# Embedding lookups: 18 slots of 128 rows copied one row at a time instead of 16, in straight code, and VectorE alone on the first half of the last step

**Trace summary.** One profiled execution on the slowest core, in us unless ns is written; L12 is line 12 of the kernel. 1 busy time (PEld: TensorE's weight loads), 2 busy tenths in 40 slices (PEclk: granted clock), 3 DMA queues, 4 the chain that ended last, 5 costly groups with the idle time before them and its releaser, 6 DMA issues.

```text
span 531.9 us, 12271 instructions
## 1 busy us (share of the span) xinstructions
PE 306.4 (58%) x3370; PEld 225.8 (42%) x3370; DVE 246.0 (46%) x375; ACT 13.8 (3%) x23; POOL 379.8 (71%) x406
## 2 busy tenths in 40 slices
PE   2899983764361742745437254376246444577676
PEld 1333332753261522635227142365126342476666
DVE  5435766654463434654246342366346532532230
ACT  1000000000000000000000000000000000021211
POOL 5777777777777777777777777777777777777700
PEclk9987897685567756677567775579558775689586
DMA  7354424444344433444344443444334443333300
GB/s 210 29 28 30 27 30 28 30 30 30 28 30 28 29 28 28 30 29 28 29 27 28 28 28 29 30 28 28 29 28 28 28 28 28 26 27 29 27 7 1
DMA packets 19968, 16.88 MB, mean 32 GB/s; under 512 B 11683, under 2 KB 12972, under 8 KB 19897
## 3 DMA queue, kind: packets, MB, share of 16 engines
q0 software_dynamic: 12800, 13.13, 31.3%
q1 hardware_dynamic: 4378, 2.68, 4.6%
q10 hardware_dynamic: 2732, 0.51, 3.5%
HBM read 16.28 MB, written 0.01 MB: 31 GB/s over the span
## 4 chain that ended last, share of the span: by engine, by line
POOL 57%; issue 23%; PE 10%; DMA 5%; DVE 2%; ACT 1%; POOLq 0%; DVEq 0%; ACTq 0%
POOL rows L307 57%; DMA rows<-in_emb,idx_step 5%; PE ps_t L446 2%; PE ps_t L477 1%; PE ps_turn L381 1%; PE ps_gram L419 1%; PE ps_feat L446 1%; PE ps_gram L397 1%; DVE vecs_mv L702 1%; DMA idx_raw<-in_idx 1%; PE ps_t L440 0%; PE ps_feat L429 0%; DVE gram_s L712 0%; PE ps_feat L440 0%; DVE gram_s L714 0%
## 5 line engine op out<-in xcount | busy, mean ns | idle before, releaser
L307 POOL DMA_INDIRECT rows<-in_emb,idx_step x400 | 378.2, 946 | 125.4 <-issue 125.1
L365 PE MATMUL ps_turn<-ident,rows 128*128 128x128 f32 x182 | 41.9, 374 | 149.2 <-DMA rows<-in_emb,idx_step 140.6
L702 DVE COPY vecs_st<-ps_turn 128x512 f32<-128x512 f32 (+1 forms) x49 | 47.0, 959 | 120.2 <-PE ps_turn L365 119.8
L365 PEld LDWEIGHTS ps_turn<-ident,rows 128*128 128x128 f32 x182 | 28.1, 188 | 164.5 <-issue 156.9
L702 DVE COPY vecs_mv<-ps_turn 64x512 f32<-64x512 f32 (+1 forms) x98 | 96.2, 982 | 0.7
L397 PE MATMUL ps_gram<-vecs_mv,vecs_st 128*32 128x54 f32 x1792 | 40.1, 272 | 33.1 <-DVE vecs_mv L702 20.1
L397 PEld LDWEIGHTS ps_gram<-vecs_mv,vecs_st 128*32 128x32 f32 x1792 | 36.7, 155 | 38.0 <-DVE vecs_mv L702 22.9
L477 PE MATMUL ps_t<-wt_sb,ht_t 128*128 128x256 f32 x128 | 50.5, 563 | 0.0
L712 DVE STREAM_TRANSPOSE gram_s<-ps_gram 128x864 f32<-128x864 f32 x16 | 17.3, 1083 | 51.4 <-PE ps_gram L397 38.4
L477 PEld LDWEIGHTS ps_t<-wt_sb,ht_t 128*128 128x128 f32 x128 | 34.7, 284 | 14.5 <-issue 7.8
L446 PE MATMUL ps_t<-feat_t,wt_sb 117*128 117x128 f32 x192 | 37.3, 348 | 0.6 <-ACT feat_t L587 0.6
(11 more groups left out here) (57 smaller groups left out, 218.4 us busy)
## 6 DMA issues: line engine op xcount, KB each, us to landing
fetched<-in_emb SPq DMA_DIRECT2D x1024, 0.2 KB
fetched<-in_emb ACTq DMA_DIRECT2D x1024, 0.2 KB
rows<-in_emb,idx_step POOLq DMA_INDIRECT x400, 3.6
wt_sb<-in_wt SPq DMA_DIRECT2D x1, 1024.0 KB
wb_sb<-in_wb SPq DMA_DIRECT2D x1, 512.0 KB
wt_sb<-in_wt SPq DMA_DIRECT2D x1, 512.0 KB
idx_raw<-in_idx SPq DMA_DIRECT2D x1, 175.0 KB, 3.2
wt_sb<-in_wt ACTq DMA_DIRECT2D x1, 128.0 KB
```

Of the source, the lines that this page charges most:

```text
L307: nc.gpsimd.indirect_dma_start(rows[:, t, h * DIM:(h + 1) * DIM], None, emb_rows, bass.IndirectOffsetOnAxis(idx_step[:, c:c + 1], 0)).then ...
L365: turned = nc.tensor.transpose(ps_turn[r % 2][:, j, :], rows[:, first + j, :], ident[:, :])
L702: moved = nc.vector.tensor_copy(to, source)
```

**Starting point.**

- time, median of three runs: 532.4 us (532.31 to 533.27)
- time of the profiled execution: 533.93 us
- span of its trace: 531.9 us
- GpSimd (POOL) busy: 379.8 us (71%)
- TensorE (PE) busy: 306.4 us (58%)
- VectorE (DVE) busy: 246.0 us (46%)
- ScalarE (ACT) busy: 13.8 us (3%)
- mean granted TensorE clock, of full speed: 0.711
- chain that ended last: POOL 57%, issue 23%, PE 10%, DMA 5%, DVE 2%, ACT 1%

**Task.**

```python
x = relu(dense @ Wb0 + bb0)              # 13 -> 512
x = relu(x @ Wb1 + bb1)                  # 512 -> 256
d = relu(x @ Wb2 + bb2)                  # 256 -> 64
sp = emb[arange(26)[None, :], sparse_idx]            # (2048, 26, 64)
T = concatenate([sp, d[:, None, :]], axis=1)         # (2048, 27, 64)
Z = einsum('bnd,bmd->bnm', T, T)
inter = Z[:, li, lj]                     # 351 pairs below the diagonal
h = concatenate([d, inter], axis=1)      # 415
h = relu(h @ Wt0 + bt0)                  # 415 -> 512
h = relu(h @ Wt1 + bt1)                  # 512 -> 256
return sigmoid(h @ Wt2 + bt2).reshape(-1)
```

**Change tried.** Two more slots are taken from GpSimd: table 24 of the second half, in steps 5 and 7. So GpSimd issues 398 indirect DMAs. The 18 slots that are copied row by row are each halved: 64 rows by SyncE's queue, 64 by ScalarE's, so each queue issues 1152 row copies instead of 1024. Even steps have two such slots, steps 1 and 3 two, steps 5 and 7 three. The loops over steps of SyncE, ScalarE and VectorE become straight code, as do steps 4 to 6 of GpSimd. In the last step the first half's move of table 25 and the second half's moves are separate, the second half's last two runs are now tables 22 to 25 and then 20 and 21, and all that ScalarE did for the first half (four spreads, the placing of `d`, two relus, the copy of `d`) is done by VectorE.

```diff
-FETCHED = TABLES - 1
-GATHERED = [min(n, FETCHED - t) for t, n in RUNS]
+GATHERS = TABLES - 1
+GATHERED = [min(n, GATHERS - t) for t, n in RUNS]
+LANDED = [32 * n for n in GATHERED[:NR - 1]] + [16]
+
+
+LAST_RUNS = [RUNS, RUNS[:NR - 2] + [(TABLES - 4, 4), (TABLES - 6, 2)]]
+LAST_BY = ["dve"] * NR + ["dve" if k % 2 else "act" for k in range(NR, 2 * NR)]
+LAST_GATHERED = [GATHERED, [n for _, n in RUNS[:NR - 2]] + [2, 2]]
 
 HEAD = 4
 HEAD_COLS = 2 * RUNS[HEAD][0]
-STEP_COLS = 2 * FETCHED
+STEP_COLS = 2 * GATHERS
...
-PARTS = 4
-PART = P // PARTS
+PART = 32
+PAIRS = STEPS // 2
+
+
+FETCH_SLOTS = ((TABLES - 1, 0, 0), (TABLES - 1, 0, 1), (TABLES - 1, 1, 0), (TABLES - 1, 1, 1), (TABLES - 2, 1, 1))
+EVEN_SLOTS, ODD_SLOTS = (0, 1), (2, 3, 4)
+SLOT_PLACE = (0, 4, 8, 12, 32)
+FETCH_PARTS = SLOT_PLACE[-1] + 4
+EXTRA_FROM = 2
+EXTRA_STEPS = tuple(2 * k + 1 for k in range(EXTRA_FROM, PAIRS))
...
-        def load_places(engine, h, q, i):
-
+        def load_places(engine, queue, slot, part, k):
+
+            p = SLOT_PLACE[slot] + 2 * queue + part
             _, places = nc.values_load_multi_w_load_instructions(
-                fetch_at[h * PARTS + q:h * PARTS + q + 1, bass.ds(i * PART, PART)], engines=(engine,),
+                fetch_at[p:p + 1, k * PART:(k + 1) * PART], engines=(engine,),
                 min_val=0, max_val=(TABLES * VOCAB - 1) * ROW_BYTES,
                 skip_runtime_bounds_check_because="the indices were clamped to their table on the chip")
             return places
 
-        def landing(side, h, p):
-            return fetched[p:p + 1, side, h * DIM:(h + 1) * DIM].bitcast(U8)
+        def landing(slot, p):
+
+            to, first = ((fetched_even, 0), (fetched_even, 1), (fetched_odd, 1), (fetched_odd, 2), (fetched_odd, 0))[slot]
+            return to[p:p + 1, first * DIM:(first + 1) * DIM].bitcast(U8)
...
-            sp.wait_ge(fetch_done, 4)
-            with sp.Fori(0, STEPS // 2) as k:
-                for side in range(2):
-
-                    sp.wait_ge(fetched_moved, k * 2 + (side + 1))
-                    for q in range(PARTS):
-                        places = load_places(mybir.EngineType.SP, 0, q, k * 2 + side)
-                        for j in range(PART):
-                            sp.dma_start(landing(side, 0, q * PART + j), emb_bytes[bass.ds(places[j], ROW_BYTES)])\
-                                .then_inc(fetch_landed[0][side][q // 2], 16)
+            sp.wait_ge(fetch_done, 5)
+            def fetch(slot, k):
+                for part in range(2):
+                    places = load_places(mybir.EngineType.SP, 0, slot, part, k)
+                    for j in range(PART):
+                        sp.dma_start(landing(slot, part * PART + j),
+                                    emb_bytes[bass.ds(places[j], ROW_BYTES)]).then_inc(fetch_landed[slot][0], 16)
+
+            for k in range(PAIRS):
+
+                sp.wait_ge(fetched_moved, k * 2 + 1)
+                for slot in EVEN_SLOTS:
+                    fetch(slot, k)
+
+                sp.wait_ge(fetched_moved, k * 2 + 2)
+                for slot in ODD_SLOTS if k >= EXTRA_FROM else ODD_SLOTS[:2]:
+                    fetch(slot, k)
...
-            with pool.Fori(0, STEPS - 1) as i:
+            def step(i, extra):
                 for staged, lo, hi in parts:
                     begin(i, staged, hi)
                     for r in range(lo, hi):
                         first = RUNS[r][0]
                         for t in range(first, first + GATHERED[r]):
                             for h in range(2):
-                                gather(t, h, rows_landed[r])
+                                if (t, h) != (TABLES - 2, 1):
+                                    gather(t, h, rows_landed[r])
+                                elif not extra:
+                                    gather(t, h, other_gathered)
+
+            with pool.Fori(0, 2 * EXTRA_FROM) as i:
+                step(i, False)
+            for i in range(2 * EXTRA_FROM, STEPS - 1):
+                step(i, i in EXTRA_STEPS)
 
             for h in range(2):
                 for staged, lo, hi in parts:
                     if h == 0:
                         begin(STEPS - 1, staged, hi)
                     for r in range(lo, hi):
-                        first = RUNS[r][0]
-                        for t in range(first, first + GATHERED[r]):
+                        first = LAST_RUNS[h][r][0]
+                        for t in range(first, first + LAST_GATHERED[h][r]):
                             gather(t, h, rows_landed_last[h][r])
...
             def turn(i, r):
 
                 first, n = RUNS[r]
-                pe.wait_ge(rows_landed[r], (i + 1) * (32 * GATHERED[r]))
+                pe.wait_ge(rows_landed[r], (i + 1) * LANDED[r])
                 if r == NR - 1:
                     pe.wait_ge(fetched_moved, i + 3)
...
             def turn_last(h, r):
 
-                first, n = RUNS[r]
+                first, n = LAST_RUNS[h][r]
                 k = h * NR + r
-                pe.wait_ge(rows_landed_last[h][r], 16 * GATHERED[r])
-                if r == NR - 1:
-                    pe.wait_ge(fetched_moved, STEPS + 2)
-                if k >= 2 and k % 2 == 0:
-                    pe.wait_ge(vecs_act, k // 2)
-                if k >= 2 and k % 2 == 1:
-                    pe.wait_ge(vecs_dve, (STEPS - 1) * NR + k // 2)
+                pe.wait_ge(rows_landed_last[h][r], 16 * LAST_GATHERED[h][r])
+                if first + n == TABLES:
+                    pe.wait_ge(fetched_moved, STEPS + h + 2)
+                if k >= 2 and LAST_BY[k - 2] == "act":
+                    pe.wait_ge(vecs_act, LAST_BY[:k - 1].count("act"))
+                if k >= 2 and LAST_BY[k - 2] == "dve":
+                    pe.wait_ge(vecs_dve, (STEPS - 1) * NR + LAST_BY[:k - 1].count("dve"))
...
-                pe.wait_ge(vecs_act, (NR * (h + 1) + 1) // 2)
-                pe.wait_ge(vecs_dve, i * NR + NR * (h + 1) // 2)
+                pe.wait_ge(vecs_dve, i * NR + LAST_BY[:NR * (h + 1)].count("dve"))
+                if h == 1:
+                    pe.wait_ge(vecs_act, LAST_BY.count("act"))
...
-                spread_last(0, 0)
-                place_d_last()
-                relu_top(i - 1, 0)
-                spread_last(0, 2)
-                relu_top(i - 1, 1)
-                spread_last(0, 4)
-                copy_d_last()
-                spread_last(0, 6)
...
-            def move_fetched(i, side, nth):
+            def place_d_last():
 
                 for h in range(2):
-                    for q in range(PARTS // 2):
-                        dve.wait_ge(fetch_landed[h][side][q], nth * (32 * PART))
+                    placed = nc.vector.tensor_copy(vecs_st[DIM * h:DIM * (h + 1), :, DSLOT],
+                                                  d_all[:, bass.ds((STEPS - 1) * STEP + h * P, P)])
+                placed.then_inc(d_placed, 1)
+
+            def copy_d_last():
+
+                d = d_all[:, bass.ds((STEPS - 1) * STEP, STEP)]
+                for h in range(2):
+                    copied = nc.vector.tensor_copy(
+                        d_t[0:DIM, h, :].rearrange("d (v u g) -> d v u g", v=4, u=2),
+                        d[:, h * P:(h + 1) * P].rearrange("d (u v g) -> d v u g", u=2, v=4))
+                copied.then_inc(d_copied, 1)
+
+            def move_fetched(i):
+
+                odd, extra = i % 2, i in EXTRA_STEPS
+                for slot in ((ODD_SLOTS if extra else ODD_SLOTS[:2]) if odd else EVEN_SLOTS):
+                    nth = i // 2 + 1 - (EXTRA_FROM if slot == ODD_SLOTS[2] else 0)
+                    for queue in range(2):
+                        dve.wait_ge(fetch_landed[slot][queue], nth * (16 * 2 * PART))
                 dve.wait_ge(rows_turned, i * NR + NR)
-                nc.vector.tensor_copy(rows[:, FETCHED, :], fetched[:, side, :]).then_inc(fetched_moved, 1)
+                if extra:
+                    moved = nc.vector.tensor_copy(rows[:, TABLES - 2:, :].rearrange("p t c -> p (t c)")[:, DIM:], fetched_odd[:, :])
+                else:
+
+                    dve.wait_ge(other_gathered, 16 * sum(n not in EXTRA_STEPS for n in range(i + 1)))
+                    moved = nc.vector.tensor_copy(rows[:, TABLES - 1, :], fetched_odd[:, DIM:] if odd else fetched_even[:, :])
+                moved.then_inc(fetched_moved, 1)
+
+            def move_fetched_last(h):
+
+                for slot in (ODD_SLOTS[:1], ODD_SLOTS[1:])[h]:
+                    for queue in range(2):
+                        nth = PAIRS - (EXTRA_FROM if slot == ODD_SLOTS[2] else 0)
+                        dve.wait_ge(fetch_landed[slot][queue], nth * (16 * 2 * PART))
+                dve.wait_ge(rows_turned, (STEPS - 1) * NR + NR)
+                if h == 0:
+                    moved = nc.vector.tensor_copy(rows[:, TABLES - 1, 0:DIM], fetched_odd[:, DIM:2 * DIM])
+                else:
```

(70 more changed lines are left out.)

**Outcome.** Change in run time: +1.7%.

| | before | after |
|---|---|---|
| median time, measured together | 533.17 us (531.45 to 534.29, 10 runs) | 542.31 us (539.94 to 544.28, 9 runs) |
| profiled execution, its span | 533.93 us, 531.9 us | 543.88 us, 541.8 us |
| GpSimd's indirect DMAs | 400 | 398 |
| last row copy issued, SyncE / ScalarE | 439.3 / 440.3 us | 478.3 / 483.6 us |

The kernel became slower: the ratio is 1.0173, with a 95% interval of 1.0148 to 1.0198. About 9 us were added.

What follows compares the result with a forecast made beforehand. GpSimd's indirect DMAs were taken to bound the kernel up to the last step. Savings of 1.3 us less 0.6 us gave 0.7 us, plus up to 2 us for an earlier landing: likeliest 531.2 us, range 527.5 to 535 us.

Steps and rivals of the forecast that it cites:

- GpSimd bounds the kernel: Up to the last step: 400 indirect DMAs at 1.26 us a slot; two fewer save at most 2.5 us, 1.26 us certainly.
- The landing before 452.36 us: Step 6's last rows, TensorE waiting 5.54 us: an earlier landing from the new traffic order saves up to 2 us more.
- VectorE's move of the fetched rows: In step 6: the move now also waits for table 24's second half, costing up to 0.2 us.
- An earlier landing would give time back: Step 6's last rows, before TensorE's last stretch: landing sooner was to save up to 2 us more.
- SyncE's queue issues one copy per 0.42 us: SyncE's row copies: 1152 end at 493 us, just before VectorE asks for them near 499 us.
- the strongest way to slower: Straight code issues copies at 0.44 us, ending at 516 us; VectorE waits some 17 us, about 547 us; slower overall: 0.22.
- VectorE alone in the last step's first half: Last two spreads of step 7's first half: VectorE alone ends near 487.3 us instead of 486.9, 0.4 us later.

**Why the prediction was wrong.**

The main cause: the extra slot of step 5 filled the time in which the two queues of row copies had paused, and without that pause one of the 16 parts of each indirect DMA landed about 17 us late. In step 6 the last rows landed at 460.5 us instead of 452.6 us, and TensorE transposed them at 461.03 us instead of 453.26 us; from there on it works to the end almost without a wait. That is 7.8 of the 9.9 us between the two spans. With only the place of one slot changed the cause stands alone: 17 slots with the extra one in step 7 take 532.15 us (ratio to the kernel before 0.9970, 0.9954 to 0.9986), with the extra one in step 5 they take 540.12 us (1.0156, 1.0122 to 1.0190).

Point by point:

- **GpSimd bounds the kernel and two indirect DMAs fewer are worth at most 2.5 us.** As an upper bound it held wherever the landings were in time, and it was worth less: 17 slots with the extra one in step 7 (one DMA fewer) take 532.15 us and 16 slots (none fewer) 532.60 us, which is a difference within the noise of both. In the changed kernel GpSimd issued its last DMA at 504.70 us instead of 505.02 us, because it waited 4.5 us for indices that VectorE stages only after the late landings.
- **The landing before 452.36 us, with which TensorE's last stretch begins, would stay where it was or come up to 2 us sooner.** This is the step that failed, and the largest term. The rows that TensorE waited for last came 7.9 us later. The forecast took the landing as given and had no price for what made it late. The kernel before showed it already: with a median landing of 3.9 us around 440 us, one DMA took 12.1 us. How long the row copies run does not decide it (with the extra slot in step 7 alone they ran until 474.1 us and the last rows of step 6 landed at 447.1 us); with 17 slots, whether both queues had paused long enough before does.
- **VectorE's move of the fetched rows, which now also waits for table 24's second half, would cost up to 0.2 us in step 6.** Too small for the changed kernel: VectorE stood idle for 5.74 us before this move, until the late part was there. Most of that is not a price of its own, since TensorE needs the same rows: from the landing to its transposes it took 0.5 us.
- **An earlier landing would give time back.** Also wrong. With step 7's copies left out of the kernel before, step 6's last rows were transposed 7.6 us sooner (445.62 us) and the ratio was 1.0004 (0.9983 to 1.0025): the last indirect DMAs then set the end. The landing at 452 us was free as it was, and one 8 us later was paid for almost in full.
- **SyncE's queue issues one copy per 0.42 us, so that 1152 end at 493 us, and the strongest way to slower is that this is too slow.** The pace was an average over pauses. Between pauses 32 copies take 12.4 to 13.3 us, the loading of their addresses included, 0.40 us each; the rest of the time before was spent waiting for moves, up to 16.8 us at once. The queues ended sooner than forecast, at 478.3 and 483.6 us, and VectorE moved the last slots at 509.9 us without waiting for them. The kernel became slower not because the queues were too slow but because after 277 us they never stood still. A step with three slots takes a queue 6 times 12.9 us or 77 us, while GpSimd needs about 62 us for its DMAs; one with two slots takes 52 us and leaves about 10. By this estimate an even step and an odd one with three slots together take the queue 129 us of about 124 us, and nothing is left to pause in.
- **VectorE alone in the last step's first half costs 0.4 us.** No cost can be measured: with 16 slots and everything else as changed the ratio is 0.9977 (0.9957 to 0.9997). Straight code and VectorE's new wait are in the same measurement, and together nothing was lost. A loss of one can hide behind a gain of another there: the new wait held VectorE's move of step 5's rows until 395.52 us instead of 388.80 us, which made the pause of the queues longer.
- **531.2 us, 527.5 to 535 us.** It took 542.31 us. The forecast named another way to be slower, at 547 us, and gave slower a chance of 0.22.

The remaining 2.1 us of the spans' difference were not isolated. A second late landing lies in them, at 495.9 us in step 7, where TensorE waited 1.2 and 1.05 us. The chain that ended last runs through both: the landing at 460.5 us, VectorE's staging of indices, for which GpSimd waited 2.7 us, and the DMA issued at 474.74 us, which took 21.2 us to land. With the extra slot in step 5 alone, whose copies end at 458.3 us, that second landing is in time, and the ratio of 1.0156 (1.0122 to 1.0190) cannot be told from the changed kernel's 1.0173 (1.0148 to 1.0198).

Shown and not shown: that the row copies make one part late is shown by leaving those of step 7 out, which took the lag of step 6 from 17.5 us to at most 0.1 us. That they all run on one DMA engine is inferred from one arrival in sixteen being late, and from each row copy being a single packet of 256 bytes in the trace; the records don't say which engine moved a packet. The load would fit: from 100 to 200 us of the changed kernel the packets of the two copy queues took 3.9% and 3.7% of the time of 16 engines, an estimated 1.2 times the time of one, beside 34% for the indirect DMAs (packet times may overlap). The Trainium skill, "DMA: Bandwidth & Descriptors", section "Why a DMA increments its semaphore by 16 and not by 1", says that each of the engines that share a DMA posts its own part of the semaphore, and that a plain DMA runs on the lowest-numbered engines, as many as its shape can be divided over, down to a single one. By that rule every row copy of both queues would load the same engine, and this trace agrees as far as it goes: 15 arrivals within 0.4 us and one 17.5 us behind. How much pause a given backlog needs stays open: with the extra slots in steps 3 and 7, 14.5 us on one queue and 6.3 us on the other did not clear it (547.01 us), while 17.3 and 15.8 us did with the extra slot in step 7 alone. That 18 slots are too many for the two queues wherever they lie is not refuted, as both placements that were tried are slow. Whether two extra slots can be placed so that they pay was not found, and copies that are spread over more engines were not tried.

**What to carry to other kernels.**

Before more work is put on a DMA queue that looks to have time left, look at the longest landings of the other queues, not at their median, and at what the queue's idle time does: here it was when the late part of the indirect DMAs caught up. Divide a queue's work by the time between its waits, not by the whole stretch, and compare that step by step with the engine that sets the pace; once it is above (77 us against 62 us) the backlog isn't cleared any more. And ask of each landing how late it may be before it counts: 452 us was free, 460 us cost about 8 us, and a part 18 us late at 338 us made GpSimd wait for nothing.

**What was not expected of the hardware.**

- An indirect DMA of 128 rows lands in 16 parts, and one part can be 8 to 18 us behind the other 15 for hundreds of microseconds while the DMA engines as a whole are 43% busy (mean from 5 to 441 us, before and after alike).
- The backlog grows slowly: in the changed kernel, with the copy queues running without a pause from 8 us, the last part was about 4 us behind at 28 us and 18 us behind at 256 us. A pause of 16.2 and 9.9 us at 261 us brought it down to 9 us, and it was 15 us again at 380 us. With the extra slot in step 7 alone it was 13 us at 382 us and gone at 403 us, after both queues had stood still for some 16 us.
- Small plain copies of 256 bytes, at 0.40 us each on two queues, are enough for this: they move 1.3 GB/s beside the 27 to 31 GB/s of the whole.
